# A transformer layer with routed experts: the shared expert's loads and sums issued from ScalarE, three blocks prepared for the router per early block, three gather buffers

**Profiler page.** The page is one execution under the profiler, slowest core; times in us unless marked ns, Lnnn a source line. Parts: engine busy times, 40 slices in busy tenths (PEclk is TensorE's granted clock), DMA queues, the critical chain, the costliest instruction groups (busy, mean ns, idle before and its releaser), DMA issues. The chain is left out here.

```text
span 2637.9 us, 44029 instructions
## 1 busy us (share of the span) xinstructions
PE 2287.8 (87%) x15379; PEld 1875.5 (71%) x15380; DVE 1365.9 (52%) x2864; ACT 1005.0 (38%) x2072; POOL 712.3 (27%) x804
## 2 busy tenths in 40 slices
PE   3789999999999999999758999937779999997887
PEld 2566777777677767767538999937767777777887
DVE  5456666666666666666423444722223344334555
ACT  0144444445444444544423333302124444442222
POOL 2233233223323322331102110075520000004555
PEclk9699999999999999999858999967889999998999
DMA  2234323322332333243213331143422222224554
GB/s 71 42 57 74 68 52 67 71 62 54 75 68 53 66 72 64 50 75 52 40 52 132 120 121 61 54 135 112 138 83 85 85 86 86 86 80 128 163 166 147
DMA packets 153300, 221.12 MB, mean 84 GB/s; under 512 B 26291, under 2 KB 97861, under 8 KB 153141
## 3 DMA queue, kind: packets, MB, share of 16 engines
q1 hardware_dynamic: 140340, 184.19, 28.1%
q0 software_dynamic: 12800, 34.75, 4.0%
HBM read 95.16 MB, written 71.14 MB: 63 GB/s over the span
## 5 line engine op out<-in xcount | busy, mean ns | idle before, releaser
L791 DVE TENSOR_REDUCE mx<-ps 128x2 f32<-128x514 f32 x512 | 351.1, 686 | 213.4 <-PE ps L447 213.3
L631 ACT ACTIVATE pT<-ps 128x514 f32<-128x514 f32 x512 | 307.5, 601 | 377.4 <-PE ps L464 374.0
L447 PE MATMUL ps<-km,q 112*128 112x258 f32 x1024 | 263.5, 339 | 91.1 <-DVE mx L791 78.7
L447 PEld LDWEIGHTS ps<-km,q 112*128 112x128 f32 x1024 | 162.4, 191 | 187.9 <-DVE mx L791 139.8
L464 PE MATMUL ps<-q,km 114*128 114x258 f32 x1024 | 233.9, 311 | 12.3 <-ACT pT L631 8.6
L1189 PE MATMUL ps<-zhi,whi 128*128 128x256 f32 x1056 | 225.6, 295 | 20.0 <-issue 17.4
L1239 DVE TENSOR_TENSOR uu<-ps,sil 128x512 f32<-128x512 f32 x132 | 91.1, 690 | 273.2 <-ACT sil L1212 239.2
L1189 PE MATMUL ps<-zlo,whi 128*128 128x256 f32 x1056 | 218.2, 287 | 14.1 <-issue 13.9
L1189 PE MATMUL ps<-zhi,wlo 128*128 128x256 f32 x1056 | 219.5, 289 | 12.2 <-issue 12.1
L1212 ACT ACTIVATE sil<-ps 128x512 f32<-128x512 f32 x132 | 78.9, 598 | 379.6 <-remote 185.3
L464 PEld LDWEIGHTS ps<-q,km 114*128 114x128 f32 x1024 | 165.1, 196 | 61.7 <-issue 31.5
(11 more groups left out here) (320 smaller groups left out, 4951.8 us busy)
## 6 DMA issues: line engine op xcount, KB each, us to landing
z<-zs SPq DMA_DIRECT2D x136, 128.0 KB, 2.0
ys<-z SPq DMA_DIRECT2D x136, 128.0 KB, 1.7
q<-qhi SPq DMA_DIRECT2D x128, 129.0 KB, 4.3
km<-khi SPq DMA_DIRECT2D x256, 64.5 KB, 3.4
xs<-in_x SPq DMA_DIRECT2D x64, 256.0 KB, 4.6
raws<-in_wu SPq DMA_DIRECT2D x12, 768.0 KB, 5.6
hscr<-h SPq DMA_DIRECT2D x34, 256.0 KB, 5.1
hb<-hscr SPq DMA_DIRECT2D x33, 256.0 KB
```

The source lines that it names most:

```text
L447: last = pe.matmul(ps[:, k, 0:NP], q2[p % U][0:MAXROW, QAT[g], t * P:(t + 1) * P], km[p % 2][0:MAXROW, k, g, :], start=True, stop=True)
L631: act.activation(pT[:, 2 * g:2 * g + 2, t, :], ps[:, 4:6, 0:N], ACT.Exp, scale=HD ** -0.5).then_inc(s_ok, 1)
L791: dve.tensor_reduce(mx[:, t, 2 * QAT[g]:2 * QAT[g] + 2], ps[:, 0:2, 0:N], AX_X, ALU.max, negate=True).then_inc(mx_ok, 1)
```

**Starting point.**

| what | value |
|---|---|
| time, median of 3 runs (lowest to highest) | 2659.37 us (2656.86 to 2667.91) |
| the profiled execution's own time | 2639.65 us |
| its span in the profile | 2637.9 us |
| PE busy | 2287.8 us (87%) |
| DVE busy | 1365.9 us (52%) |
| ACT busy | 1005.0 us (38%) |
| POOL busy | 712.3 us (27%) |
| scatter calls (L1624) | 130, 980 ns each |
| gather calls (L1923) | 130, 1018 ns each |

**Computes.**

```python
def _L0_ffn_ref(x, w12, w3, shared_w1, shared_w2, shared_w3, router_w, expert_bias):
    b, s, d = x.shape
    xf = x.reshape(-1, d)
    shared = jax.nn.silu(xf @ shared_w1.T) * (xf @ shared_w2.T) @ shared_w3.T
    scores = jax.nn.sigmoid(xf @ router_w.T)
    _, top_idx = jax.lax.top_k(scores + expert_bias, TOP_K)
    mask = jax.nn.one_hot(top_idx, N_EXPERTS, dtype=xf.dtype).sum(axis=-2)
    gates = scores * mask
    h12 = jnp.einsum('td,ehd->teh', xf, w12)
    h1, h2 = jnp.split(h12, 2, axis=-1)
    h = jax.nn.silu(h1) * h2 * gates[:, :, None]
    routed = jnp.einsum('teh,edh->td', h, w3)
    return (shared + routed).reshape(b, s, d)
...
h = h + _L0_ffn_ref(_layernorm(h, axis=-1), ...)
```

**Change tried.** The first program takes 9 early blocks with up to three preparations each instead of 11 with two; it still ends at block 22. The routing starts in the ninth block (piece 2) instead of the twelfth (piece 1). `store_acc` and `load_h` are issued by ScalarE, behind the second part's `head`; SyncE keeps the preparation's traffic, then loads all blocks to scatter in a row. The weights are converted one part at a time inside block 0. In the third program there are three gather buffers in `raws` in place of two, and the sums that they are added to are read into the three `zx` buffers.

```diff
-    X1 = K // 3
-    XN = 2 * X1
+    X1 = 9
+    XN = 22
     NX = 3
+    AT = (0, 1, 3)
...
+    def half(j):
+        return j // NX % 2 if j % NX == 2 else 1 - j // NX % 2
...
             load_h(sp, 0)
-            load_w(0)
             for dst, src in consts:
                 sp.dma_start(dst, src).then_inc(b_load, 16)
             sp.dma_start(raw[1][:, 0:P], a["earlier"]).then_inc(b_load, 16)
-            load_x(0)
-            load_x(1)
+            load_w(0)
+            for j in range(NX):
+                load_x(j)
...
-            for k in range(XN):
-                if k > 0:
-                    store_acc(sp, k - 1)
-                    if k < XN - 1:
-                        load_h(sp, k + 1)
-                if k < X1:
-                    if 2 * k + 3 < EXTRA:
-                        load_x(2 * k + 3)
...
-                elif k >= X1 + 3:
-                    per = -(-(K - NX) // (XN - X1 - 3))
-                    for s in range(NX + per * (k - X1 - 3), min(K, NX + per * (k - X1 - 2))):
-                        load_s(s)
-            store_acc(sp, XN - 1)
+            for k in range(X1):
+                if NX * k < EXTRA:
+                    keep_x(NX * k + 2)
+                if NX * (k + 1) < EXTRA:
+                    load_x(NX * k + 3)
+                if k < X1 - 1:
+                    keep(k + 1)
...
+            for s in range(K):
+                load_s(s)
             sp.wait_ge(acc_out, 16 * XN)
...
@@ tensor
                     hidden(pe, k, u)
+                    if u == 3 and NX * k < EXTRA:
+                        turn_x(NX * k + 2)
...
@@ scalar
             for k in range(XN):
                 for u in range(NS):
+                    if k == 0 and u < NS - 1:
+                        weights(u + 1)
                     silu(act, k, u)
                     head(act, k, u)
-                    if k < X1 and u < 2:
-                        high_x(2 * k + u)
+                    if u == 1 and k > 0:
+                        store_acc(act, k - 1)
+                        if k < XN - 1:
+                            load_h(act, k + 1)
+                    if NX * k < EXTRA and u in AT:
+                        high_x(NX * k + AT.index(u))
...
@@ route
+                if (k, u) == (X1 - 1, 2):
+                    keys()
...
-                if (k, u) == (X1 + 3, 2):
+                if (k, u) == (X1 + 2, 2):
                     slots(0)
                     slots(1)
...
@@ third program
-    yg = [raw[q][:, 0:GOT].rearrange("p (t c d) -> p t c d", t=LT, c=TOP) for q in range(2)]
-    hc = [raw[q][:, GOT:GOT + LT * D].rearrange("p (t d) -> p t d", t=LT) for q in range(2)]
+    yg = [raws[:, q * GOT:(q + 1) * GOT].rearrange("p (t c d) -> p t c d", t=LT, c=TOP) for q in range(NX)]
+    hc, hc_in, y_in, out_d = zx, zx_in, zs_out, zx_out
...
-            for k in range(XN, K):
-                if k > XN:
-                    store_acc(sp, k - 1)
-                    if k < K - 1:
-                        load_h(sp, k + 1)
-                while at < k and at - 2 <= combined(k)[-1]:
-                    store_c(at - 2)
-                    load_c(at)
-                    at += 1
+            for c in range(B):
+                if c >= NX:
+                    store_c(c - NX)
+                load_c(c)
...
@@ third program, scalar
                     head(act, k, u)
+                    if u == 1 and k > XN:
+                        store_acc(act, k - 1)
+                        if k < K - 1:
+                            load_h(act, k + 1)
...
@@ third program, gpsimd
-                if c >= 2:
-                    pool.wait_ge(cb_ok, c - 1)
+                if c >= NX:
+                    pool.wait_ge(cb_ok, c - NX + 1)
```

More of the change, by code:

```diff
@@ L1152, in norm, with load_h, store_acc @@
         last.then_inc(done, 1)
[L1155 to L1160, removed]
+    def load_h(eng, k):
+        eng.dma_start(hb[k % 2][:], hscr[k]).then_inc(hb_in[k % 2], 16)
+    def store_acc(act, k):
+        act.wait_ge(acc_ok, k + 1)
+        act.dma_start(hscr[k], acc[:]).then_inc(acc_out, 16)
     def turn(pe, k):
@@ L1165, in turn @@
             pe.wait_ge(lo_ok3, k)
-            pe.wait_ge(lox_ok, min(2 * k, EXTRA))
-        if k > X1 + 2:
+            pe.wait_ge(lox_ok, min(NX * k - 1, EXTRA))
+        if k > X1 + 1:
             pe.wait_ge(pos_ok, 1)
@@ L1288, in _ @@
             sp.dma_start(raw[1][:, 0:P], a["earlier"]).then_inc(b_load, 16)
-            load_x(0)
-            load_x(1)
+            load_w(0)
+            for j in range(NX):
+                load_x(j)
             keep(0)
-            load_x(2)
+            sp.wait_ge(r_hi, 2)
+            load_w(1)
             load_h(sp, 1)
@@ L1295, in _ @@
             keep_x(1)
-            sp.wait_ge(r_hi, 2)
-            load_w(1)
             load_w(2)
@@ L1302, in _ @@
                 sp.dma_start(zs[n * P:(n + 1) * P, :], zero[:]).then_inc(b_load, 16)
-            for k in range(XN):
-                if k > 0:
-                    store_acc(sp, k - 1)
-                    if k < XN - 1:
-                        load_h(sp, k + 1)
-                if k < X1:
-                    if 2 * k + 3 < EXTRA:
-                        load_x(2 * k + 3)
[L1311 to L1325, removed]
-                        load_s(s)
-                elif k >= X1 + 3:
-                    per = -(-(K - NX) // (XN - X1 - 3))
-                    for s in range(NX + per * (k - X1 - 3), min(K, NX + per * (k - X1 - 2))):
-                        load_s(s)
-            store_acc(sp, XN - 1)
+            for k in range(X1):
[5 more added lines that the diff above has]
+                    keep(k + 1)
+                if NX * (k + 1) < EXTRA:
+                    load_x(NX * k + 4)
+                if NS + k < NU:
+                    load_w(NS + k)
+                if NX * (k + 1) < EXTRA:
+                    keep_x(NX * k + 3)
+                    keep_x(NX * k + 4)
+                    load_x(NX * k + 5)
+            sp.wait_ge(tx_ps, EXTRA)
+            sp.wait_ge(zm_out, 16 * X1)
+            for p in range(NX):
+                sp.wait_ge(zx_out[p], 16 * held[p])
+            for s in range(K):
+                load_s(s)
             sp.wait_ge(acc_out, 16 * XN)
@@ L1337, in turn_x @@
                 pe.wait_ge(zx_ok, j + 1)
-                pe.wait_ge(lo_ok3, j // 2 + 1)
+                pe.wait_ge(lo_ok3, j // NX + (2 if j % NX == 2 else 1))
                 if j > 0:
@@ L1359, in logits_x @@
                 pe.wait_ge(lox_ok, j + 1)
-                logits(X1 + j, 1 - j // 2 % 2)
+                logits(X1 + j, half(j))
             def places():
@@ L1365, in places @@
                 pe.wait_ge(th_ok, 2)
-                pe.wait_ge(lo_ok3, X1 + 3)
+                pe.wait_ge(lo_ok3, X1 + 2)
                 pe.matmul(ps[:, 5, :], earlier[:], mask[:, 0:BANK], start=True, stop=True)
@@ L1381, in _ @@
                         output(pe, k - 1, NS - 1)
[L1382 to L1390, removed]
+                    if u == 0 and k < X1:
+                        logits(k, k % 2)
+                        if k > 0:
+                            logits_x(NX * k - 1)
+                    if NX * k < EXTRA:
+                        if u in (1, 2):
+                            logits_x(NX * k + u - 1)
+                        if u in (0, 1):
+                            turn_x(NX * k + u)
                     if u == 2 and k < XN - 1:
                         turn(pe, k + 1)
-                if k == X1 + 1:
+                if k == X1:
                     places()
@@ L1404, in high_x @@
                 act.wait_ge(tx_ps, j + 1)
-                act.activation(zhi[1 - j // 2 % 2][:].rearrange("p f l -> p (f l)"), ps[:, 6, :], ACT.Copy).then_inc(hix_ok, 1)
-            weights(0)
+                act.activation(zhi[half(j)][:].rearrange("p f l -> p (f l)"), ps[:, 6, :], ACT.Copy).then_inc(hix_ok, 1)
             act.wait_ge(b_load, 16 * (len(consts) + 1))
@@ L1411, in _ @@
             z_high(act, 0)
-            for u in range(1, NS):
-                weights(u)
+            weights(0)
             for k in range(XN):
                 for u in range(NS):
+                    if k == 0 and u < NS - 1:
+                        weights(u + 1)
                     silu(act, k, u)
                     head(act, k, u)
-                    if k < X1 and u < 2:
-                        high_x(2 * k + u)
+                    if u == 1 and k > 0:
[4 more added lines that the diff above has]
+                        high_x(NX * k + AT.index(u))
                     if u == 2 and k < XN - 1:
@@ L1423, in _ @@
                         weights(NS + k)
-                    if k == X1 and u == 0:
+                    if k == X1 - 1 and u == 1:
                         act.wait_ge(lg_ps, K)
@@ L1428, in _ @@
                         act.activation(sc[:, BANK:WIDE], ps[:, 7, 0:NE], ACT.Tanh, scale=0.5).then_inc(th_ok, 1)
+            store_acc(act, XN - 1)
         @block.vector
@@ L1437, in low_x @@
```

(96 more changed lines are left out.)

**After the run.** New time over old: 1.0238, so slower.

The changed kernel takes 2717.72 us (median of 10, 2712.7 to 2723.68), the kernel before 2656.19 us (median of 10, 2640.92 to 2667.91) beside it: 1.0238 of the time before, 95% interval 1.0213 to 1.0262. It is slower, by 61.5 us; the forecast was 2550.

What follows compares the result with a forecast made beforehand. The prediction took SyncE's queue, doing two jobs beside the scatter, as the bound where the change acts. About 100 us in the first program and 10 in the last stage made 2659 less 110, 2550 us, range 2510 to 2595.

Steps and rivals of the forecast that it cites:

- the ten remaining blocks at 18 to 21 us end at 1860 to 1885: First program: late shared-expert blocks run past the scatter at this rate; tiles then begin about 100 us sooner than near 1975.
- the queue's double work: First program, 1750 to 1980 us: SyncE waits in order for scattered buffers before storing a block's sum and loading the next.
- The terms before that step: First program: logits end about 32 us sooner, near 1610; routing takes 2.75 blocks; scatter starts near 1670, lasts 180 us.
- the forecast's own way to a longer time: ScalarE loads right before VectorE wants it; 4 us stall in each of 33 blocks gives about 2680 us; slower: 0.03.
- to give back about 10 us: Last stage, 12.9 us of waits for the block's sum: three gather buffers and a free queue return about 10 us.

**Why the prediction was wrong.**

**The main cause, which the forecast had not: TensorE does not run beside an uninterrupted run of GpSimd's scatter calls.** From 1700 to 1850 us of the changed kernel it issued 62 matmuls, one per 2.4 us, while GpSimd made 107 calls, one per 1.4 us, without a pause; from 1850 to 2000 us, with the scatter over, it issued 1244. At 8.3 per us the first stretch lacks 1182 matmuls, 142 us. With the 130 calls replaced by plain stores of the same rows from SyncE to fixed places (sorting by expert left out), at 184 GB/s, TensorE issued 797 in 100 us, the experts' tiles began at 1862.9 us instead of 2012.3 and the kernel took 2572.42 us.

The step that failed is "the ten remaining blocks at 18 to 21 us end at 1860 to 1885". Beside the scatter these ten blocks took 332 us (from the sum of the 12th block to that of the 22nd, 1674.4 to 2006.4), one of them 177.8; with the plain stores they took 183 us, 18.3 each, and the tiles began inside the forecast's 1860 to 1885. So the rate was right for everything but the scatter beside it, which the sum put at nothing. The forecast had read TensorE's slow stretch in the kernel before, 1043 matmuls in 230 us, as waiting for SyncE's queue, and so took it to end with the queue's double work.

The terms before that step added up, in part by luck. The scatter was forecast to begin near 1670 us and to last to about 1855, and ran from 1669 to 1850. But the logits ended at 1591.7 us, not near 1610, and the routing then took 77 us, not 60 (2.75 blocks of 22 us): the two errors cancelled. The tiles of the kernel before, which the forecast put near 1975 us, began at 1956.0.

**What the old coupling was worth was read the wrong way round.** The forecast called SyncE's queue, which waited for scattered buffers and for TensorE's sums in one order, the bound. It was also the brake: when TensorE fell behind, the next blocks to scatter weren't loaded, GpSimd paused, and TensorE caught up. In the kernel before, these rows, which the forecast did not use, show it: its waits from 1320 to 1990 us (total, times, longest), its timeline of TensorE, and three stretches of it.

```profile
POOL mark L1620 <- DMA z<-zd: 55.0, 6, 15.4
SPq L1160 <- DVE acc L1253: 239.1, 21, 25.2
SPq L1282 <- DMA zs<-z,idxs: 19.0, 3, 9.2
PE ps L1189 <- issue: 33.9, 33, 3.2
```
```profile
1775.27 0.37 PE L1189 MATMUL ps<-zlo,whi 128*128 128x256 f32 x1 [2.43 <-issue]
1777.38 0.37 PE L1189 MATMUL ps<-zlo,whi 128*128 128x256 f32 x1 [1.74 <-issue]
1779.47 0.37 PE L1189 MATMUL ps<-zhi,whi 128*128 128x256 f32 x1 [1.72 <-issue]
1781.57 0.37 PE L1189 MATMUL ps<-zhi,whi 128*128 128x256 f32 x1 [1.73 <-issue]
1782.28 0.79 PE L1189 MATMUL ps<-zhi,wlo 128*128 128x256 f32 x2 [0.34 <-issue]
```
```profile
1775.00:1780.00 5.00, 1.12 (x3) 0.57 (x2) 0.00 (x0) 0.00 (x0) 1.93 (x2) 0.50 0.22 79
1780.00:1785.00 5.00, 2.87 (x11) 2.50 (x11) 1.34 (x2) 1.42 (x3) 0.00 (x0) 0.50 0.00 0
1790.00:1800.00 10.00, 10.00 (x89) 10.00 (x88) 4.01 (x7) 3.25 (x6) 5.95 (x7) 1.00 0.51 171
```

GpSimd stood still for 55.0 us in six pauses, waiting for the next block to scatter (the first row). The queue was held by the shared expert's sums (the second row, of which 143.5 us in eight waits after 1700 us) far more than by scattered buffers (the third, 19.0 us). In the stretches GpSimd (the fifth busy time) stops before 1780, and TensorE is back to two matmuls in 0.79 us at 1782. TensorE's own idle time put down to "issue" was the sign that the forecast passed over: 33.9 us in 33 waits on the hidden layer's line.

The change removed the brake; its scatter ran without such a pause. With one wait put back, which holds the loads for the scatter to the shared expert's sums, and ScalarE still issuing, the tiles began at 1950.9 us, against 2012.3 as changed and 1956.0 before, and the kernel took 2653.27 us, against 2717.72 as changed and 2665.1 for the kernel before, measured beside it: the feedback was worth the whole loss of the first program.

**What it is not.** A starved supply of instructions: with ten late blocks run by TensorE from a loop that, once the scatter was over, moved no instruction packet in 100 us at full rate, it issued 63 matmuls in the same 150 us beside the scatter, in the loop's second pass, and the kernel took 2724.52 us. (The Trainium skill's page "Runtime: NRT & Kernel Launch", section "Instruction fetch mechanics", says that long programs stream their instructions in blocks of 16 KiB by a DMA queue. The seven packets of 0.11 MB that the written-out program moved in such 100 us agree.) Nor the amount moved: with the scatter's loads left out and 95 GB/s in all, 56 matmuls in 140 us. Nor the loads that ScalarE issues late, the forecast's own way to a longer time: VectorE waited 22.1 us for them in the first program, 23.9 before, and from 1850 to 2000 us TensorE was 98% busy all the same.

The Trainium skill's page "SBUF — State Buffer", section "Who interferes with whom", says of the on-chip memory's ports that "DMA never contends with a compute engine". For transfers issued by SyncE and ScalarE the runs here agree (TensorE 93% busy beside 184 GB/s). Beside those that GpSimd makes TensorE issued 62 matmuls where it issues 1244 without them; whether that comes about at these ports or elsewhere no run here shows, so the sentence is no promise that TensorE keeps its pace. Which part of such a call does it, its making, the transfers of its queue or the places that they go to, was not tried.

**The third program** was to give back about 10 us and lost 19.3. A load that ScalarE issues right before VectorE wants it was there in the trace: nine waits of 16.6 us in sum. But with the load issued one part earlier the waits were gone and the program was no shorter (292.9 us, 288.2 as changed), and with two gathers in flight instead of three it was 287.9. Only with the sums and loads back on SyncE's queue, three buffers kept, did it fall, to 271.7 us, and the kernel to 2706.14. So 16.5 of the 19.3 us came with taking them off SyncE's queue. That queue's order changed along with the issuer, and which of the two costs the time is open.

**What to carry to other kernels.**

Idle time that the profile puts down to "issue", in steps of one length, inside an accumulation without waits, is time taken by something that the chain of waits can't name: see which engine was busy through each such stretch and stopped at its end. A wait that seems to couple two jobs needlessly may be what lets the slower one breathe; before it is removed, look at what the other does in the pauses, and pace the freed job by the slower one's progress. Where a place is known ahead, plain stores from SyncE did beside TensorE what GpSimd's indirect calls could not.

**What the runs showed of the hardware.**

- Through an uninterrupted run of GpSimd's indirect calls (107 in 150 us of the changed kernel) TensorE's instructions start on a grid of 0.70 us, and a matmul comes every 2.4 us on average instead of every 0.12. VectorE and ScalarE are spared: in the middle of it, at 1747.75 us, their four steps for a hidden part (`sil`, `uu`, `hhi`, `hlo`) start 0.63, 0.72 and 0.67 us apart, and after it, at 1852.39 us, 0.63, 0.72 and 0.66 us apart.
- It sets in late. In the changed kernel the scatter began at 1669 us and TensorE issued 43 matmuls from 1675 to 1680, and 9 from 1685 to 1690. In the kernel with the loads for the scatter held to the shared expert's sums, a run of 12 calls in 15 us left TensorE 89 matmuls, 6 per us. In the kernel before, it ended within 6 us of the start of the last call.
- The direction of the transfer isn't what decides it: in the third program of the changed kernel, beside gathers, which write on-chip memory where the scatter writes off-chip, TensorE starts at 2499.70, 2500.40, 2501.12, 2501.83, 2502.55 and 2503.26 us, with a few instructions between. From 2498.97 us it takes 4.3 us for the first 13 matmuls of a hidden part, at a clock of 0.99, where all 24 take 2.8 us elsewhere.
